# Four placements moved within the attention body: the eviction of Y, the norm of the batch after next and its transposes, the inverse denominators

## The diff under test

The diff moves four placements. ScalarE evicts the first three quarters of Y behind the exponentials of heads 8, 11 and 15, where they stood behind those of heads 7, 10 and 14, while TensorE computes them where it did. TensorE's transposes of the normalised batch after next, and ScalarE's eviction of them, stand at head 2 behind the last quarter of Y, and stood at head 1. VectorE normalises that batch behind head 0's maxima, and inverts the denominators behind head 5's (6's in the two last bodies); both stood ahead of those maxima.

```diff
--- before.py
+++ after.py
@@ -627,10 +627,10 @@
                         max_scores(*behind, slice(0, 2))
                     if t == 0:
                         project_v(i, par)
-                    if a and t == 1:
-                        turn_x(i + 2)
                     if t == 2:
                         values(i - 1, 1 - par, 3)
+                    if a and t == 2:
+                        turn_x(i + 2)
                     if t == 4:
                         turn_max(i, 1)
                     if a and t in PROJ_STEPS:
@@ -843,10 +843,10 @@
             def body(i, par, a=True, m=True):
                 for t in range(H):
                     exps(i, t)
-                    if a and t == 1:
-                        turn_x(i + 2, par)
                     if t == 2:
                         values(i - 1, 1 - par, 3)
+                    if a and t == 2:
+                        turn_x(i + 2, par)
                     if t == 4:
                         high_max(i, 1)
                     if m and t == 12:
@@ -855,8 +855,8 @@
                         part1(i + 2, (t - 8) // 3)
                     if a and t in (10, 13):
                         part2(i + 2, (t - 10) // 3)
-                    if t in VALUE_STEPS:
-                        values(i, par, VALUE_STEPS.index(t))
+                    if t - 1 in VALUE_STEPS:
+                        values(i, par, VALUE_STEPS.index(t - 1))
                     if t == 9:
                         turn_h2(i)
                     if t == 12:
@@ -1349,14 +1349,10 @@
                         low_max(i, 1)
                     if a and t in ROPE_STEPS:
                         rope_part(i + 2, ROPE_STEPS.index(t))
-                    if t == (5 if a else 6):
-                        invert(i)
                     if m and t == 13:
                         low_max(i + 1, 0)
                     if t == 12:
                         logits_in(i)
-                    if a and t == 0:
-                        norm_first(i + 2, 3)
                     if t == 14:
                         residual(i)
                         dve.wait_ge(s["x2_sb"], i + 2)
@@ -1365,6 +1361,10 @@
                         maxima(i, H - LAG + t)
                     elif m:
                         maxima(i + 1, t - LAG)
+                    if t == (5 if a else 6):
+                        invert(i)
+                    if a and t == 0:
+                        norm_first(i + 2, 3)
                     if t == 15:
                         norm_second(i)
 
```

## The computation

```python
mod = (silu(c) @ wmod).reshape(8, 6, 1, 128)
sa, ca, ga, sb, cb, gb = (mod[:, k] for k in range(6))     # ga, gb kept away from zero
h = layernorm(x) * (1 + ca) + sa                           # x: [8, 512, 128] f32
q, k, v = h @ Wq.T + bq, h @ Wk.T + bk, h @ Wv.T + bv      # 16 heads of 8
q, k = rope(q), rope(k)
att = softmax(causal(q @ k.T / sqrt(8)))
x = x + ga * ((att @ v) @ Wo.T + bo)
h = layernorm(x) * (1 + cb) + sb
x = x + gb * moe(h)     # 8 experts, top 2, capacity 768, gelu, layernorm of the sum
```

## The kernel as it stood

| | us |
|---|---|
| median of 3 runs | 670.12 (669.29 to 673.57) |
| the profiled execution: its own time | 669.07 |
| its span | 667.3 |
| TensorE busy | 485.2 (73%) |
| VectorE busy | 428.8 (64%) |
| GpSimd busy | 393.7 (59%) |
| ScalarE busy | 288.8 (43%) |

### Its profile

The page is one execution under the profiler, slowest core; times in us unless marked ns, Lnnn a source line. Parts: engine busy times, 40 slices in busy tenths (PEclk is TensorE's granted clock), DMA queues, the critical chain, the costliest instruction groups (busy, mean ns, idle before and its releaser), DMA issues.

```text
span 667.3 us, 12490 instructions
## 1 busy us (share of the span) xinstructions
PE 485.2 (73%) x3564; PEld 284.4 (43%) x3564; DVE 428.8 (64%) x1238; ACT 288.8 (43%) x510; POOL 393.7 (59%) x518
## 2 busy tenths in 40 slices
PE   4568998998989989999989886310037998897300
PEld 2224555555544554555545443200015776666300
DVE  4768758858778588587756502687785565441187
ACT  1511666756665666666665763110003223232022
POOL 3835294575764846658635564395035777777464
PEclk9957999999999999999989997555557999898855
DMA  8455225326145252351440092401001233231544
GB/s 226 97 120 124 70 46 123 70 53 160 20 96 134 47 133 50 69 145 24 108 117 3 25 263 72 134 0 8 0 18 38 82 85 112 72 93 49 165 123 126
DMA packets 91506, 58.33 MB, mean 87 GB/s; under 512 B 38160, under 2 KB 86416, under 8 KB 91152
## 3 DMA queue, kind: packets, MB, share of 16 engines
q1 hardware_dynamic: 87968, 51.04, 30.8%
q0 software_dynamic: 3072, 6.49, 3.4%
q10 hardware_dynamic: 432, 0.39, 0.3%
HBM read 31.91 MB, written 25.99 MB: 87 GB/s over the span
## 4 chain that ended last, share of the span: by engine, by line
PE 34%; DVE 18%; POOL 15%; issue 11%; DMA 10%; SPq 6%; ACT 5%; DVEq 0%; POOLq 0%; ACTq 0%
PE S L529 7%; PE S L484 5%; PE S L538 4%; POOL Y L968 4%; PE S L731 4%; PE S L504 4%; ACT PT L787 3%; DVE nmx L1230 3%; DMA den_scr<-Y 2%; DVE rope L1417 2%; POOL PT L962 2%; PE S L722 2%; POOL PT L1101 2%; PE S L463 2%; POOL acc_scr L1109 2%
## 5 line engine op out<-in xcount | busy, mean ns | idle before, releaser
L1230 DVE TENSOR_REDUCE nmx<-S 128x1 f32<-128x448 f32 (+6 forms) x352 | 190.1, 585 | 88.1 <-PE S L486 86.0
L787 ACT ACTIVATE PT<-S 128x512 f32<-128x512 f32 x320 | 169.0, 597 | 38.0 <-PE S L504 37.9
L962 POOL TENSOR_SCALAR_AFFINE_SELECT PT<-PT 128x256 f32<-128x256 f32 x256 | 97.3, 429 | 82.4 <-ACT PT L787 82.4
L484 PE MATMUL S<-Kt,Qt 96*128 96x512 bf16 (+7 forms) x512 | 114.0, 301 | 16.3 <-DVE nmx L1230 12.3
L504 PE MATMUL S<-Qt,Kt 98*128 98x512 bf16 (+3 forms) x512 | 95.8, 304 | 15.6 <-ACT PT L787 12.0
L529 PE MATMUL S<-PT,V 128*32 128x512 f32 (+3 forms) x1056 | 80.0, 445 | 4.0 <-POOL PT L962 4.0
L1101 POOL DMA_INDIRECT PT<-h_scr,Qt x48 | 50.8, 1058 | 51.7 <-issue 45.3
L486 PE MATMUL S<-masks 128*128 128x64 bf16 (+2 forms) x352 | 74.3, 213 | 0.0
L484 PEld LDWEIGHTS S<-Kt,Qt 96*128 96x128 bf16 x512 | 43.8, 102 | 60.3 <-DVE nmx L1230 32.4
L504 PEld LDWEIGHTS S<-Qt,Kt 98*128 98x128 bf16 x512 | 41.2, 98 | 55.7 <-ACT PT L787 23.5
L1109 POOL DMA_INDIRECT acc_scr<-PT,Qt x48 | 49.1, 1024 | 19.4 <-issue 13.4
(11 more groups left out here) (204 smaller groups left out, 711.7 us busy)
## 6 DMA issues: line engine op xcount, KB each, us to landing
Qt<-qk_scr SPq DMA_DIRECT2D x32, 192.0 KB, 3.5
Kt<-qk_scr SPq DMA_DIRECT2D x32, 192.0 KB, 3.6
qk_scr<-parts SPq DMA_DIRECT2D x31, 192.0 KB, 2.8
acc_scr<-zrow SPq DMA_DIRECT2D x2, 2048.0 KB, 12.7
V<-in_w SPq DMA_DIRECT2D x16, 256.0 KB, 3.3
qk_scr<-parts SPq DMA_DIRECT2D x31, 128.0 KB, 2.8
h_scr<-h SPq DMA_DIRECT2D x9, 256.0 KB, 2.9
X<-in_x SPq DMA_DIRECT2D x8, 256.0 KB, 4.4
```

Source lines behind the costliest of these rows:

```text
L484: pe.matmul(bank[:, e * w:e * w + w], queries, Kt[0:TROWS, par, j, 0:w], start=(e == 0), stop=False)
L787: act.activation(o, bank if k < 2 else bank.rearrange("p (h n) -> p h n", h=2), ACT.Exp, scale=SCALE)\
L962: pool.affine_select(out=block[:, :, t, :], in_=block[:, :, t, :], compare_op=ALU.is_ge, fill=0.0, base=QH * t, pattern=[[0, 4], [1, QH]], ...
L1230: dve.tensor_reduce(nmx[:, hf, t % 2, first:first + pairs, t // 2], S[:, EXP_BANKS + n % MAX_BANKS, 0:pairs * w].rearrange("p (e n) -> p e ...
```

## Expected

TensorE was taken to set the pace in the attention bodies. Terms of -1.0, -0.7, +0.5, +0.3 and +0.2 gave -0.7 us a body, -4 to -5 us of 670.12 over six or seven: 665.5 us, range 659 to 673.

## Timing with the edit

Change in run time: +6.0%.

| | before | changed |
|---|---|---|
| median, us | 671.85 (4 runs, 669.29 to 675.64) | 712.03 (4 runs, 707.94 to 713.58) |
| ratio to before | | 1.0595, interval 1.0527 to 1.0663 |
| the profiled execution's own time, us | 669.07 | 707.94 |
| its span, us | 667.3 | 706.2 |
| TensorE busy, us | 485.2 | 509.3 |

The account below looks back on a forecast made before the run.

Parts of the forecast that it names:

- Two small waits: TensorE's waits in one body: 1.02 us at head 5 for a maximum, 1.20 us after head 15 for a score bank.
- the inverse: Behind head 5's maxima the reciprocal no longer holds them: about 1.0 us of TensorE's wait goes, the inverse comes 0.4 us later.
- the norm: Behind head 0's maxima it only moves a VectorE wait; its transposes behind another Y lose perhaps 0.2 us a body.
- Y: Evicted later, it wins 0.7 us at head 15, and loses 0.5 us around head 11 and 0.3 us at head 9.
- the small wait after head 15: TensorE's 1.20 us wait for a score bank shrinks by 0.7 us, as head 15's exponentials no longer follow Y's eviction.
- the 0.4 us: The inverse comes some 0.4 us later, since 1.42 us of maxima now stand ahead of it.
- strongest way to a slower kernel: Denominators' trip through memory to normalisation and projection is the real cycle; won waits return, 1.0 us holds stay: 677 us.
- The 0.5 us: Around head 11 Y's later eviction frees the shared bank near 272.9, where the output projection began at 272.27: 0.5 us lost.
- The 0.3 us: At head 9 the transposes of h2 lose about 0.3 us, as a later eviction holds their shared bank longer.

## Looking back

### Why the prediction was wrong

Forecast was 665.5 us with a range of 659 to 673; the changed kernel took 712.03 us against 671.85. Two small waits shrank as forecast, but the steps on the inverse, the norm and Y failed, and the clock was left out.

**The main cause.** Each of the three moves lengthened a wait of TensorE in another part of the body, and behind those longer waits TensorE ran on at half clock. A body grew from 44.15 to 51.20 us; 4.0 us of that is the clock in two groups of matmuls (product with V 4.05 instead of 2.36 us, output projection 6.01 instead of 3.68 us). The moves share out the 40 us like this: the inverse alone, in the kernel before, cost 12.4 us (684.29); the norm and its transposes on top of it added 16.3 (700.54); the later eviction of Y added the last 11.5 (712.03). In another order the shares differ: with the norm and Y moved, the inverse cost 21.3 us (690.73 without it).

**Right: the small wait after head 15.** The forecast was that head 15's exponentials, no longer behind Y, start sooner and TensorE's 1.20 us there shrink by 0.7 us. It shrank to 0.61 us in every kernel that evicts Y later.

**Wrong: the inverse.** The step said that moving it behind head 5's maxima wins TensorE's 1.0 us, and that an inverse 0.4 us later is of no account. The 1.0 us was won at head 5 in the body that the forecast was read from, but it was priced in six or seven bodies: in the kernel before, that wait was 0.23, 1.11, 0.33, 1.02 and 0.44 us in five bodies, 3.1 us in all, which is 0.5 us a body over six. With that for the 1.0, the forecast's own terms sum to about -0.2 us a body and not -0.7. TensorE in two of those bodies of the kernel before:

```profile
168.27 0.39 PE L484 MATMUL S<-Kt,Qt 96*128 96x512 bf16 x1 [1.11 <-DVE nmx L1230]
...
211.86 0.39 PE L484 MATMUL S<-Kt,Qt 96*128 96x512 bf16 x1 [0.33 <-DVE nmx L1230]
```

And the 0.4 us was counted by the clock on the wall and not beside TensorE's walk, which had just become a microsecond faster; measured from the inverse's end to the next product with V, the lead over TensorE fell from 3.3 us (255.42 to 258.76) to 1.8 us (265.35 to 267.14). The normalisation of Y on GpSimd had no slack for that: it already waited 0.18 us for the inverses. With this move alone it waited 1.88 us, ScalarE behind it 4.12 us instead of 2.43, and TensorE 1.89 us before head 12's scores. Moreover the wait that the move was to save needs the denominators to be late. Once TensorE's wait at head 1 had grown they were not: in the changed kernel their fetch was issued at 228.35 and takes some 1.7 us, VectorE came to head 5's maxima at 230.79, and the inverse behind them began at 232.18, so that the later place lost the maxima's whole 1.4 us. The forecast named this cycle as its strongest way to a slower kernel, and priced it at 677 us, with no term for the clock.

**Wrong: the norm.** The step said that it "moves a VectorE wait and takes none away", and the transposes that moved with it were priced at 0.2 us a body. Together they measured 16.3 us in all. What it missed is what GpSimd does at the new place: the norm's four operations met GpSimd's two modulation operations and took 2.97 us instead of 1.59. With VectorE's order untouched and GpSimd made to wait for the norm, they took 1.10 us, TensorE's wait at head 1 fell from 3.19 to 1.32 us, and the kernel from 712.03 to 692.83 us. That run decides between contention and mere order. The place before was clear of the modulation by 0.25 us only. The Trainium skill, page "SBUF — State Buffer", section "Who interferes with whom", says that such a VectorE operation and a GpSimd operation hold their shared port pair in turn and whole; the trace agrees, as two of the four norm operations took 1.24 and 1.30 us and ended 0.08 us after the GpSimd operation beside them.

**Wrong in size: Y.** The step set -0.7 us at head 15 against +0.5 us before the output projection and +0.3 us at head 9. The 0.5 us was 0.65 us in most bodies of the changed kernel and 1.0 to 1.25 us with the inverse put back, so that nothing else delayed head 12. The 0.3 us did not come: in the six bodies of the loop TensorE began head 9's transposes without a wait. Two effects were left out. The projection after that wait can run at the low clock: with the inverse put back and GpSimd's modulation made to wait for the norm, so that only Y was late, three of six projections still took 5.3 us instead of 3.67, and with the inverse alone put back one of six did. And the sooner exponentials of head 15 start the masks and the modulation 0.6 us sooner, into the norm: with the norm back in its old place it took 2.43 us, and TensorE waited 2.1 us at head 1.

**Missing altogether: the clock.** Every term was a wait taken away or added, at one price for each microsecond. The traces show another price: behind the waits of 3.19 us at head 1 the product with V took 3.8 to 4.05 us, and behind 1.32 us, with the modulation made to wait, it took 2.36 us. The Trainium skill, page "TensorE: Matmul & The Clock Gate", section "HAM oscillation — how this bites in real kernels", describes this pattern of a wait followed by a stretch at half rate, paid anew in each turn of a loop; this trace agrees as to the pattern, with the granted clock at 0.50 behind the wait at head 1 and in the projection.

What stays open: Y's move alone on the kernel before wasn't run, so its 11.5 us is known only on top of the others, and how it splits between the bank, the modulation and the clock isn't measured. The transposes were moved with the norm in every run, so their own share isn't measured either.

### What to carry to other kernels

A wait on an engine off the critical path often spaces its neighbours; before taking it away, follow what comes next round the whole loop, and count each arrival against the pace of the bottleneck engine, which the same change has just altered. Before moving a VectorE operation between SBUF tiles, look at what GpSimd does at the new moment and how wide the margin at the old one is. In a loop that keeps TensorE at full clock, price an added wait by the half-clock stretch that may follow it, here 2.3 us in the output projection behind a wait of 1.0 us at head 12.

### What the runs showed of the hardware

- VectorE's tensor_scalar of 128x128 f32 from SBUF to SBUF took 0.34 us beside an idle GpSimd, 0.46 us beside its masks (affine_select), and up to 1.32 us beside its tensor_tensor operations of 1.27 us. Beside the masks the norm's operations began every 0.37 us, as the masks did, so a block for the whole length of the other engine's operation shows beside the tensor_tensor operations and not beside the masks.
- A wait of the same length may or may not be followed by the lower clock: with the inverse put back, projections behind waits of 1.03 us took 5.35 us in one body and 3.67 us in another of one execution. In the kernel before, the clock stayed at 1.00 from 70 to 338 us, with waits of up to 1.20 us in each body. Behind waits of 2.1 us at head 1 the clock fell in two of five bodies in one kernel, and behind waits of 2.0 us there in five of five in another, whose product with V took 3.6 to 4.05 us.
- Adding one wait to GpSimd, and no other change to what the engines do, took 19.2 us off a kernel of 712 us.
